# Routing moved from a phase of its own after each batch into the next batch's attention groups, with one shared MLP over all tokens

### Which function is being tuned?

```python
x = x + attn(layernorm(x))          # x: (4, 1024, 512), 16 heads of 128, causal
x = x + ffn(layernorm(x))
# attn: q = rmsnorm(x @ wq), latent = x @ w_kv_down, k from latent, rope on q and k,
#       softmax(q k^T) v, then @ wo
# ffn, on all 4096 tokens:
scores = sigmoid(x @ router.T)                      # 64 experts in 8 groups
# the best 4 groups by the sum of their two best scores, then the best 8 experts in them
topk_w = 2.5 * scores[topk] / scores[topk].sum()
pos = running number of the choice in its expert, over all tokens   # at most CAP = 256 kept
buf[e, pos] = x[token]
y = (silu(buf @ w_gate) * (buf @ w_up)) @ w_down    # 64 experts, inner width 176
out = sum of weighted y per token + (silu(x @ sh_gate) * (x @ sh_up)) @ sh_down
```

### What was edited?

One block, `pipeline`, now holds the attention of all four batches; each engine has one loop over the batches. In the last group of a batch (`over`) the next batch's x is loaded into `stage`, normalised, transposed, and its latent and first projection are made, in the steps of the group. In the first group of the next (`fresh`) the last output rows are added, `acc` is stored to the output and loaded again with the next x. In each of the 8 groups of batches 1 to 3 one tile of the batch before is routed: its row is loaded back from the output, normalised, turned, its logits, choice, place and entries are made in small pieces (`LEVELS`) between the steps' other work, and its 8 choices are scattered in the next group. The sigmoid is made from Exp and a reciprocal. `qT` holds two pairs of tiles in place of all, and `xnT` is laid out by tile. `route_last` then routes the last batch in two quads as before, and computes the shared MLP of all 8 quads: two of them between the routing's stages, six behind, with rows and base loaded again for the first six (batches 0 to 2). It also scatters 48 of the last batch's 64 choices, so 16 stay in `experts`.

```diff
-EARLY = 2 * TOPK
-LATE = (CHOICES - EARLY) // GROUPS
+EARLY = 6 * TOPK
...
-            with nc.Fori(0, BATCH) as b:
-                with ExitStack() as st:
-                    attend(nc, a, b, sem, sb, st, mm3, rsqrt, RSQRT_OPS, dict(
-                        ident=ident, ident_b=ident_b, kvd=kvd, wq_col=wq_col, newton=newton, wqk_split=wqk_split,
-                        wvo_split=wvo_split, psT=psT, psX=psX, psS=psS, acc=acc, rope=rope, causal=causal, scratch=scratch))
-                with ExitStack() as st:
-                    route(nc, a, b, sem, sb, st, mm3, rsqrt, RSQRT_OPS, routing)
...
+            with ExitStack() as st:
+                pipeline(nc, a, sem, sb, st, mm3, dict(
+                    routing, ident_b=ident_b, kvd=kvd, wq_col=wq_col, newton=newton, wqk_split=wqk_split, wvo_split=wvo_split,
+                    rope=rope, causal=causal))
+            with ExitStack() as st:
+                route_last(nc, a, sem, sb, st, mm3, rsqrt, RSQRT_OPS, routing)
...
+Kind = namedtuple("Kind", "route first fresh over last")
+
+
+def batches(eng, body):
+
+    def batch(b, route, more):
+        body(b, 0, b * GROUPS, Kind(route, not route, route, False, False))
+        with eng.Fori(1, GROUPS - 1) as g:
+            body(b, g, b * GROUPS + g, Kind(route, False, False, False, False))
+        body(b, GROUPS - 1, b * GROUPS + (GROUPS - 1), Kind(route, False, False, more, not more))
+
+    batch(0, False, True)
+    with eng.Fori(1, BATCH - 1) as b:
+        batch(b, True, True)
+    batch(BATCH - 1, True, False)
...
+    def project_at(kind, n):
+        if kind.last:
+            return []
+        at = {7: [0], 8: [1, 2], 9: [3], 10: [4], 11: [5, 6], 12: [7]} if kind.over else {5 + t: [t] for t in range(TILES)}
+        return at.get(n, [])
...
+    def x_turn_at(kind, n):
+        return {3: [0], 4: [1, 2], 5: [3, 4], 6: [5, 6], 7: [7]}.get(n, []) if kind.over else []
+
+    def x_norm_at(kind, n):
+        return {3: [0, 1], 4: [2, 3], 5: [4, 5], 6: [6, 7]}.get(n, []) if kind.over else []
+
+    def lat_at(kind, n):
+        return {6: 0, 8: 1}.get(n) if kind.over else None
+
...
+    def front(kind):
+
+        return 3 if kind.fresh else 0
+
+    RT_TURN, RT_LOGIT, RT_CHOOSE, RT_SLOT, RT_ROWS, RT_PRODS, RT_SUMS, RT_ENTRY = 3, 4, 8, 11, 11, 12, 14, 15
+    LEVELS = {(RT_CHOOSE, 0): (0, 1), (RT_CHOOSE, 1): (2, 3), (RT_CHOOSE, 2): (4,), (RT_CHOOSE, 3): (5,), (RT_CHOOSE, 4): (6,),
+              (RT_CHOOSE + 1, 0): (7,), (RT_CHOOSE + 1, 1): (8,), (RT_CHOOSE + 1, 2): (9,), (RT_CHOOSE + 1, 3): (10,),
+              (RT_CHOOSE + 1, 4): (11, 12), (RT_CHOOSE + 2, 0): (13,), (RT_CHOOSE + 2, 1): (14,), (RT_CHOOSE + 2, 2): (15, 16),
+              (RT_CHOOSE + 2, 3): (17,), (RT_CHOOSE + 2, 4): (18,)}
+    SCATTER_AT = {3: [0], 4: [1], 5: [2], 6: [3], 7: [4], 8: [5], 9: [6], 10: [7]}
+
...
+        def load_row(b, g, p):
+
+            hold(sp, acc_out[p], 16 * b)
+            sp.dma_start(xr[:], out_rows[bass.ds((b - 1) * SEQ + g * P, P), :]).then_inc(S["xr_in"], 16)
+
...
+            if kind.fresh:
+                store_acc(b, G, 0)
+                load_row(b, 0, 0)
+                store_acc(b, G, 1)
+                load_acc(b, 0)
+                store_row(G)
+                store_acc(b, G, 2)
+                load_acc(b, 1)
+                store_acc(b, G, 3)
+                load_acc(b, 2)
+                load_acc(b, 3)
+            elif kind.route:
+                store_row(G)
+            if not kind.first:
                 sp.wait_ge(S["rows_made"], G * TILES)
             sp.dma_start(wvo[:].bitcast(F32), m["wvo_split"][bass.ds(g, 1)].squeeze(0)).then_inc(S["wvo_in"], 16)
...
+                load_row(b, g + 1, 3)
...
+        def products(R):
+
+            hold(pool, S["r_onehot"], R + 1)
+            nc.gpsimd.tensor_tensor(prod_row, onehot, row[:].unsqueeze(1).to_broadcast([P, TOPK, EXPERTS]),
+                                    ALU.mult).then_inc(S["r_prods"], 1)
+            nc.gpsimd.tensor_tensor(prod_score[:], onehot, score[:].unsqueeze(1).to_broadcast([P, TOPK, EXPERTS]),
+                                    ALU.mult).then_inc(S["r_prods"], 1)
...
-        hold(pool, S["late_scattered"], (b + 1) * (16 * LATE * GROUPS))
+                if kind.over and n == 2:
+                    newton_x(b + 1)
+                if kind.route and n == front(kind) + 1:
+                    newton_row(R)
+                if kind.route and n == min(SCATTER_AT):
+                    hold(pool, S["entries_made"], 3 * (R + 1))
+                if kind.route:
+                    for j in SCATTER_AT.get(n, []):
+                        scatter(j)
+                if kind.route and n == RT_PRODS:
+                    products(R)
+                if rms_at(kind, n) is not None:
+                    norm_qk(G + 1, rms_at(kind, n))
+
...
+        def row_front(R):
+
+            dve.wait_ge(S["xr_in"], 16 * (R + 1))
+            nc.vector.bn_stats(stats2[:], xr[:]).then_inc(S["r_front"], 1)
...
+        def low_row(R, bank):
+            dve.wait_ge(S["r_high"], R + 1)
+            nc.vector.tensor_tensor(xrT[:, 1], bank[:].rearrange("p (c n) -> p c n", n=P), xrT[:, 0].bitcast(F32),
+                                    ALU.subtract).then_inc(S["r_low"], 1)
+
+        def choose(R, level):
...
+        def slot_rows(R, bank):
+
+            dve.wait_ge(S["r_placed"], R + 1)
+            nc.vector.tensor_scalar(half[:], bank[:, 0:EXPERTS], float(P), float(P * P - 1), ALU.is_ge, ALU.mult).then_inc(S["r_rows"], 1)
+            hold(dve, S["r_rows"], 3 * R + 1)
+            nc.vector.scalar_tensor_tensor(row[:], bank[:, 0:EXPERTS], float(P), half[:], ALU.mult, ALU.subtract).then_inc(S["r_rows"], 1)
+            nc.vector.tensor_tensor(seen[:], seen[:], chosen[:], ALU.add).then_inc(S["r_seen"], 1)
+            hold(dve, S["r_rows"], 3 * R + 2)
+            nc.vector.tensor_tensor(row[:], row[:], number2[:], ALU.add).then_inc(S["r_rows"], 1)
+            nc.vector.tensor_tensor(onehot, number[:].unsqueeze(1).to_broadcast([P, TOPK, EXPERTS]),
+                                    expert[:].unsqueeze(2).to_broadcast([P, TOPK, EXPERTS]), ALU.is_equal).then_inc(S["r_onehot"], 1)
+
+        def sums(R):
+            dve.wait_ge(S["r_prods"], 2 * R + 2)
+            nc.vector.tensor_reduce(score_k[:], prod_score[:], AX.X, ALU.add).then_inc(S["r_sums"], 1)
+            nc.vector.tensor_reduce(row_f[:], prod_row, AX.X, ALU.add).then_inc(S["r_sums"], 1)
+            hold(dve, S["r_sums"], 5 * R + 1)
+            nc.vector.tensor_reduce(score_sum[:], score_k[:], AX.X, ALU.add).then_inc(S["r_sums"], 1)
+            hold(dve, S["r_sums"], 5 * R + 3)
+            nc.vector.tensor_scalar(score_sum[:], score_sum[:], 1e-20, None, ALU.add).then_inc(S["r_sums"], 1)
+
+        def entries(R):
+            hold(dve, S["r_sums"], 5 * R + 4)
+            nc.vector.reciprocal(score_sum[:], score_sum[:]).then_inc(S["r_sums"], 1)
+            hold(dve, S["scattered"], 16 * TOPK * (R + 1))
+            nc.vector.tensor_copy(trow[:], row_f[:]).then_inc(S["entries_made"], 1)
+            nc.vector.tensor_copy(tentry[:, :, 0], token[:].to_broadcast([P, TOPK])).then_inc(S["entries_made"], 1)
...
+            def between(n, place):
+
+                if not kind.route:
+                    return
+                if n == front(kind) and place == 1:
+                    row_front(R)
+                if n == front(kind) + 2 and place == 1:
+                    row_normed(R)
+                for level in LEVELS.get((n, place), ()):
+                    choose(R, level)
+                if n == RT_ROWS and place == 4:
+                    slot_rows(R, bank["slot",])
+                if n == RT_SUMS and place == 1:
+                    sums(R)
+                if n == RT_ENTRY and place == 1:
+                    entries(R)
+
             for n in range(STEPS):
                 if n + 2 < STEPS:
                     row_max(G, n + 2)
...
+        def turn_row(R, bank, free):
+            pe.wait_ge(S["r_normed"], R + 1)
+            pe.wait_ge(*free)
+            for c in range(CHUNKS):
+                last = nc.tensor.transpose(bank[:, c * P:(c + 1) * P], xr[:, c * P:(c + 1) * P], ident[:])
+            last.then_inc(S["r_turned"], 1)
+
+        def logits(R, bank, free):
+            pe.wait_ge(S["r_low"], R + 1)
+            pe.wait_ge(*free)
+            for c in range(CHUNKS):
+                last = mm3(bank[:, 0:EXPERTS], parts(xrT, c), parts(rt, c), c == 0, c == CHUNKS - 1)
+            last.then_inc(S["logits"], 1)
+
+        def slots(R, bank, free):
+            pe.wait_ge(S["r_chosen"], R + 1)
+            pe.wait_ge(S["r_seen"], R + 1)
+            pe.wait_ge(*free)
+            nc.tensor.matmul(bank[:, 0:EXPERTS], before[:], chosen[:], start=True, stop=False)
+            nc.tensor.matmul(bank[:, 0:EXPERTS], ones[:], seen[:], start=False, stop=True).then_inc(S["r_placed"], 1)
+
         free = [None, None]
...
+        products(0)
```

(192 more changed lines are left out.)

1058 lines of the change are left out of this document (667 added, 391 removed).

### What did one profiled run look like?

One profiled execution on the slowest core, in us unless ns is written; L12 is line 12 of the kernel. 1 busy time (PEld: TensorE's weight loads), 2 busy tenths in 40 slices (PEclk: granted clock), 3 DMA queues, 4 the chain that ended last, 5 costly groups with the idle time before them and its releaser, 6 DMA issues. The chain is left out here.

```text
span 3622.6 us, 67356 instructions
## 1 busy us (share of the span) xinstructions
PE 3146.6 (87%) x20900; PEld 2722.9 (75%) x20900; DVE 2386.8 (66%) x5098; ACT 1720.7 (47%) x4024; POOL 1449.5 (40%) x2172
## 2 busy tenths in 40 slices
PE   3499999976999999769999986899999845999997
PEld 1389888864888898558889874788988724887786
DVE  2466776666677666766766766576677654777775
ACT  2255655512555555135555641465565302555553
POOL 0143443323334333323433423243344156777776
PEclk6699999966999999679999996899999957999999
DMA  8401100021001010210101012010110124999997
GB/s 278 164 26 38 41 26 32 18 79 65 23 31 41 26 38 13 87 58 28 41 26 38 26 56 74 27 42 26 38 41 12 68 71 130 235 243 242 237 238 159
DMA packets 171856, 288.04 MB, mean 80 GB/s; under 512 B 27201, under 2 KB 104897, under 8 KB 161585
## 3 DMA queue, kind: packets, MB, share of 16 engines
q1 hardware_dynamic: 118544, 199.91, 16.1%
q0 software_dynamic: 38400, 67.36, 9.9%
q10 hardware_dynamic: 14752, 18.88, 1.5%
HBM read 212.60 MB, written 73.58 MB: 79 GB/s over the span
## 5 line engine op out<-in xcount | busy, mean ns | idle before, releaser
L473 POOL TENSOR_TENSOR attnT<-scaled,attnT 128x256 fp32r<-128x256 f32 x256 | 188.9, 738 | 888.6 <-ACT attnT L550 887.0
L674 DVE TENSOR_TENSOR pT<-bank,pT 128x512 fp32r<-128x512 f32 (+3 forms) x768 | 401.6, 551 | 47.2 <-ACT pT L563 44.9
L537 ACT ACTIVATE probs<-psS,nmax 128x128 f32<-128x128 f32 (+7 forms) x512 | 388.8, 759 | 26.7 <-DVE nmax L655 26.7
L563 ACT ACTIVATE pT<-bank 128x512 fp32r<-128x512 f32 (+3 forms) x768 | 353.7, 503 | 98.2 <-PE bank L811 92.5
L655 DVE TENSOR_REDUCE nmax<-psS 128x1 f32<-128x128 f32 (+7 forms) x512 | 383.7, 750 | 4.5 <-PE psS L796 4.3
L92 PE MATMUL bank<-pT,lat 128*128 128x256 f32 (+1 forms) x1280 | 367.4, 287 | 0.0
L93 PE MATMUL bank<-pT,lat 128*128 128x256 f32 (+1 forms) x1280 | 360.5, 282 | 0.0
L94 PE MATMUL bank<-pT,lat 128*128 128x256 f32 (+1 forms) x1280 | 359.7, 281 | 0.0
L811 PE MATMUL bank<-ident,probs 128*128 128x128 f32 x2304 | 340.9, 275 | 17.6 <-DVE pT L674 17.2
L611 DVE TENSOR_REDUCE ss<-sq 128x4 f32<-128x512 f32 x256 | 175.3, 685 | 239.9 <-ACT sq L516 239.9
L459 POOL TENSOR_TENSOR newt<-newt,newton 128x16 f32<-128x16 f32 x256 | 68.7, 268 | 660.3 <-DVE rn L639 645.2
(11 more groups left out here) (266 smaller groups left out, 9443.6 us busy)
## 6 DMA issues: line engine op xcount, KB each, us to landing
wqk<-wqk_split SPq DMA_DIRECT2D x32, 1280.0 KB, 5.5
wvo<-wvo_split SPq DMA_DIRECT2D x32, 1024.0 KB, 4.8
gu_raw<-in_w_gate SPq DMA_DIRECT2D x64, 352.0 KB, 4.7
gu_raw<-in_w_up SPq DMA_DIRECT2D x64, 352.0 KB, 6.4
dn_raw<-in_w_down SPq DMA_DIRECT2D x64, 256.0 KB, 3.8
wqk_split<-part ACTq DMA_DIRECT2D x10, 1024.0 KB, 7.8
acc<-in_x SPq DMA_DIRECT2D x10, 1024.0 KB, 7.8
wvo_split<-vo ACTq DMA_DIRECT2D x16, 512.0 KB, 7.7
```

Source lines behind the costliest of these rows:

```text
L473: nc.gpsimd.tensor_tensor(attnT[:, 1, h, at], scaled[u % 2][:], attnT[:, 0, h, at].bitcast(F32), ALU.subtract).then_inc(S["attn_low"], 1)
L537: nc.scalar.activation(probs[n % 4][:, 0:(t + 1) * P], psS[:, n % 2, 0:(t + 1) * P], ACT.Exp, bias=nmax[:, n % 4:n % 4 + 1], scale=1.0, ac ...
L563: nc.scalar.activation(pT[u % 2][:, 0, 4 * c:4 * c + k, (n % 2) * P:(n % 2 + 1) * P], psT[c][:, 0:k * P].rearrange("p (j q) -> p j q", q=P ...
L674: nc.vector.tensor_tensor(pT[u % 2][:, 1][at], psT[c][:, 0:k * P].rearrange("p (j q) -> p j q", q=P), pT[u % 2][:, 0][at].bitcast(F32), AL ...
```

### How long did it take before?

| what | before |
|---|---|
| time, median of 3 runs | 3627.8 us |
| the profiled execution | 3624.43 us, span 3622.6 us |
| PE busy | 3146.6 us (87%) |
| VectorE busy | 2386.8 us (66%) |
| ScalarE busy | 1720.7 us (47%) |
| GpSimd busy | 1449.5 us (40%) |
| first weights of attention asked for, first and last batch | 131.2 and 2253.2 us |
| table of slots read by the experts | 3023.4 us |

### What was predicted before the run?

PE was taken to set the pace in the middle attention groups. From 3628 us, 433 removed and about 220 added gave near 3415, taken as 3405 us since VectorE may be hidden better; range 3335 to 3490.

### What happened to the run time?

The edit cost 0.67% of the run time.

The changed kernel took 3648.74 us (median of 20 runs, 3640.91 to 3668.99), the kernel before, beside it, 3624.09 us (20 runs): a ratio of 1.0067, 95% interval 1.0052 to 1.0081. It is slower by 0.7%.

The account below looks back on a forecast made before the run.

Parts of the forecast that it names:

- 433 us removed: Whole kernel: three routes 303 us, openings' idle time 87 us and scatters behind the last route 43 us would go.
- 220 added: Whole kernel: router's PE work 60 us, new waits 70 us, six quads of shared MLP 100 us, less some 10 us.
- the last stage: Behind the loop: six MLP quads add 100 us; two beside the routing leave its length as it was, less some 10.
- the routing in the groups: Attention groups: 24 routed tiles add 60 us of PE work, plus 2 us of new waits in each of 24 groups.
- the openings: Batch starts: 206 matmuls take 28 us in place of 57, so three openings save 87 us.
- Three routes: Between the batches' attentions: three routes of 101 us each are removed, 303 us.
- The scatters ahead of the experts: Behind the last route: PE stands 65 us during GpSimd's 48 scatters; with 16 left, 43 us go.
- 21 us of waits at the changes of batch: At each of three batch changes: 7 us of new waits from alternating banks and acc's store and reload.
- the price of a routed tile in a group: Attention groups: about 18 short matmuls a tile, 2.5 us of PE work, and 2 us of new waits a group.
- Six quads behind the routing: Last stage: 60 matmuls of 512 columns a quad, 0.23 us each at full clock, 16 to 17 with turns, 100 us.
- the two beside it: Last routing: two MLP quads beside it leave its length as it was, less some 10 us.
- The strongest way to a slower kernel: Routed groups: VectorE's chained levels delay every step by 0.6 us or more, 230 us, time about 3640; no separate chance.

Follow-up runs that it names:

- run 22: No run's number: 22 counts steady groups in the changed kernel without the routing of batches 0 to 2, 3449.01 us, ratio 0.954.

### Why was the prediction wrong?

A time of 3405 us was forecast, from 433 us removed and 220 added (the sum itself is near 3415), and 3649 measured, where the kernel before took 3624. The direction was wrong. Most of what was to be removed was removed; the two parts that were added, the routing inside the attention and the longer last stage, cost about 405 us and not 198.

**Main cause.** In the profiled executions the change buys back 298 us of routes, 46 us ahead of and in the experts (most of it scatters) and 44 us of attention, 388 us in all. It pays 196 us for routing 24 tiles inside the attention groups, 209 us for a last stage of 307 us where a route took 98, and 5 us ahead. Both prices were measured by a run of their own, as the difference of the ratios to the kernel before. With nothing routed in the groups the ratio was 0.954 and not 1.0067, 191 us less than the changed kernel. With the shared MLP left out of the last stage it was 0.9593, 172 us less.

Term by term the forecast was short by 119 us for the last stage, by 88 us for the routing in the groups, by 22 us for the openings, and by some 7 us for the rest.

**What was removed was sized rightly, with one exception.** Three routes went, 303 us forecast and 298 measured. The scatters ahead of the experts were put at 43 us less, and the stretch from the experts' first load to the end is 46 us shorter, for 48 scatters now run beside the MLP. The openings were put at 87 us less, with 21 us of waits at the changes of batch, 66 in all; with nothing routed in the groups the attention is only 44 us shorter than before. The steady groups lost the rest and more: in that run 22 of them came 37 us later in all than at 70.0 us each. PE waits 2.3 us in such a group for GpSimd's square root for q and k, and not 1.4, because a counter now follows each wait of that chain: its steps start 0.40 us apart and not 0.30, and behind many of these pauses the granted clock falls for some 4 us. With the counter taken out of this one chain of the changed kernel, the groups that route nothing came from 72.1 back to 70.0 us; the whole kernel gained 14 us (ratio 1.0029 against 1.0067), since its routed groups stood for other things.

**The step that failed first: the price of a routed tile in a group.** It was put at 2.5 us of PE work and 2 us of waits. It was 8.1 us: in the middle batch PE was busy 28.8 us longer (3.6 us a tile) and stood 36.0 us longer (4.5 us a tile). The number of matmuls was forecast rightly, 145 more for 8 tiles, 18 each; at the 0.138 us apiece of the groups before they are 2.5 us (an estimate), and the rest of the 3.6 goes with a mean clock of 0.98 and not 0.99. So it is the waits that were mis-sized. PE was 97% busy in these groups before, and the forecast took the idle 30% of VectorE as room. The routed groups kept VectorE at 76% and yet PE stood some 7 us a group, by the trace all of it for VectorE. (A group was taken as 68 us with VectorE busy for 47; it is 70.0 with 49, which changes nothing in the sum.) The engines' work is one fixed list each: an added task stands between two others that someone waits for, and on PE it takes one of only two banks that values, rows, projections and turns share.

That the places in the order count, two runs say. With the same work, but the place matmul and what follows from it one step later, the kernel was 28 us faster, and PE's wait at that matmul fell from 2.4 to 0.7 us a group, of which 0.6 us came back at another. With them two steps later it was 152 us slower, because GpSimd then made the products behind its normalisation of q and k, and VectorE stood 6.6 us a group for them. A third run says that less work alone need not help: with 19 of VectorE's operations per tile left out (2 us a group, of some 10 that the routing added), the time stayed what it was (ratio 1.0058 against 1.0067, intervals that overlap), and PE's longest waits kept their 2.5 and 1.7 us. How the 7 us between the better ordered routed group (77.3 us) and the groups before (70.0) split among VectorE's other pieces was not measured; by the estimate above 2.5 us of them are matmuls. That all of the waits would go with a better order isn't shown: the best order tried left most of them.

**The second step that failed, and the larger one: the shared MLP in the last stage.** Six quads behind the routing were put at 16 to 17 us each, 100 us, and the two beside it at 10 us less than nothing.

The two beside the routing: the last entries for the table stood 136 us behind the attention, where they stood 97 us into the route before, which had two quads beside it as well, and 91 us without the MLP. That is 39 us more and not 10 less. Behind them the stage took 171 us. PE was busy for 132 of these, at a mean clock of 0.73 and 0.74; at full clock that would be some 97 us (an estimate from these figures), which is what the forecast had. So the work was sized rightly and the clock was not: the forecast scaled the matmuls to full clock, 0.23 us for 512 columns, and that is some 35 us of the 71 missing. Most of the rest is PE standing idle: 18 us for rows that were asked for behind the landing of a store, and 14 us for base sums that had not yet freed their bank. The rows were tested: asked for earlier, the kernel was 19 us faster and a quad took 24 us. The share of the clock was read from the trace and not tested by a run. The changed kernel in stretches of 10 us:

```profile
2951.00:2961.00 10.00, 7.55 (x30) 4.83 (x29) 3.95 (x6) 2.22 (x4) 0.00 (x0) 1.00 0.25 95
2961.00:2971.00 10.00, 10.00 (x28) 6.68 (x29) 1.38 (x2) 0.00 (x0) 0.00 (x0) 0.66 0.28 105
2971.00:2981.00 10.00, 7.58 (x31) 5.05 (x29) 3.37 (x6) 2.22 (x4) 0.00 (x0) 1.00 0.00 0
2981.00:2991.00 10.00, 9.96 (x22) 6.38 (x23) 1.97 (x3) 0.00 (x0) 0.00 (x0) 0.54 0.26 99
```

The second number is PE's busy time, the decimal ahead of the last two numbers the granted clock. Behind each pause of 2.5 us, in which PE waits for a base sum to free its bank, the next stretch runs at 0.66 or 0.54, near half speed, with next to no idle time in it. The Trainium skill, in "TensorE: Matmul & The Clock Gate", section "A second HAM failure mode: psum-queue depth-cycling", describes short idles between groups of matmuls, frequent enough that the clock swings between its two levels, and this trace agrees. A term worked out "at full clock" was the wrong one for a stage that pauses as this one does.

**The overlap.** The forecast took the MLP as work that PE could do while it waits in the routing. The room was there: without the MLP, PE was done with the routing 47 us behind the attention and then stood idle for 110 us, while GpSimd made products and scattered. Little of it was used. The MLP kept PE busy for 182 us more and made the stage 172 us longer, so some 10 us of it were hidden. The trace shows two reasons: VectorE and PE take the MLP's pieces in one list with the routing's, so that the first choice came 52 us behind the attention and not 28, and PE stood 16 us for the low part of a quad's rows that VectorE makes behind the last entries. No run tried an order that uses this room better.

**What the forecast's other side said.** The strongest way to a slower kernel was named as VectorE's chained levels delaying each step of the routed groups by 0.6 us or more, 230 us on top of what was allowed for, with a time of about 3640. The kernel took 3649, and that is luck: the groups cost 88 us more than allowed and not 230, the other 148 came from elsewhere, and with most of those levels left out the time did not move.

### What carries over to other kernels?

In this kernel, work moved from a stage that idles into a stage whose limiting engine is 97% busy cost all of that engine's share, and rather more again in waits, however idle the engine was that did most of it; price each added task by whom it makes wait at its place in the order. Before a stage of matmuls is costed at full clock, look whether it will pause: a stage that waits 2.5 us now and then is better costed at the clock of a stage like it. Idle time of an engine hides added work only if its list reaches that work when the idle time comes. An increment added behind each wait (here a counter) can be dear in a chain of twelve waits that the busiest engine waits for.

### What did the runs show that was not expected?

A wait of PE of 2.3 us, in groups at full clock, was followed by 4 us at a granted clock of 0.67; the same groups with a wait of 1.5 us kept 1.00 throughout. It didn't follow every time: of four groups of the changed kernel with the same wait, three took 72.5 us and one, with the clock at 1.00 throughout, 71.0. So 0.9 us of GpSimd cost 1.0 us in that group and 2.5 us in the others. The same two lengths, 71.0 and 72.5 us, return in the steady groups of the kernel that routes nothing in them.

Matmuls of 512 columns started 0.43 us apart in the low state of the clock and 0.23 us in the high one. One stretch of the changed kernel's MLP shows both:

```profile
2785.64 0.63 PE L98 MATMUL bank<-xsT,gu_sh 128*128 128x512 f32 x1
2786.07 0.63 PE L99 MATMUL bank<-xsT,gu_sh 128*128 128x512 f32 x1
...
2787.78 0.40 PE L98 MATMUL bank<-xsT,gu_sh 128*128 128x512 f32 x1
2788.01 0.40 PE L99 MATMUL bank<-xsT,gu_sh 128*128 128x512 f32 x1
```

The first number is the start, the second how long one takes; they overlap. The Trainium skill gives 426.7 and 215.7 ns for this ("TensorE: Matmul & The Clock Gate", section "Wait — 56ns, not 53.3ns?"), and the trace agrees with both to within 0.02 us.
